# Attention: the transpose of the maxima ahead of the peak matmuls, the negation behind the first exponential, ScalarE's loop written out

**Profile.** One profiled execution on the slowest core, in us unless ns is written; L12 is line 12 of the kernel. 1 busy time (PEld: TensorE's weight loads), 2 busy tenths in 40 slices (PEclk: granted clock), 3 DMA queues, 4 the chain that ended last, 5 costly groups with the idle time before them and its releaser, 6 DMA issues. The chain is left out here.

```text
span 5963.9 us, 94576 instructions
## 1 busy us (share of the span) xinstructions
PE 5023.7 (84%) x31801; PEld 2107.7 (35%) x31801; DVE 4267.7 (72%) x4827; ACT 3457.2 (58%) x6146; POOL 1426.5 (24%) x885
## 2 busy tenths in 40 slices
PE   5776775775766999995789999999999999999955
PEld 3233233233233666662223333333333333333323
DVE  5985985985982111114568888888888888888866
ACT  5664664764742111111557777777777777777730
POOL 2844853853852000004750000000000000000014
PEclk8997997997998999997889999999999999999977
DMA  3203003003003121213321111111111111111155
GB/s 114 87 22 106 1 18 110 1 18 96 1 29 117 58 69 60 70 60 87 96 78 40 31 36 36 31 40 32 36 35 31 40 32 36 35 31 40 31 108 132
DMA packets 361993, 317.27 MB, mean 53 GB/s; under 512 B 169844, under 2 KB 330440, under 8 KB 359880
## 3 DMA queue, kind: packets, MB, share of 16 engines
q1 hardware_dynamic: 346728, 269.82, 16.5%
q0 software_dynamic: 14848, 42.09, 2.3%
HBM read 184.71 MB, written 126.55 MB: 52 GB/s over the span
## 5 line engine op out<-in xcount | busy, mean ns | idle before, releaser
L1479 DVE TENSOR_REDUCE at_mpart<-at_ps 128x1 f32<-128x1024 f32 x2080 | 2449.8, 1220 | 469.7 <-PE at_ps L1357 386.0
L1462 ACT ACTIVATE at_E<-at_ps 128x512 f32<-128x512 f32 x4096 | 2130.5, 601 | 647.3 <-PE at_ps L1369 565.5
L1369 PE MATMUL at_ps<-at_qs,at_ks 98*128 98x512 bf16 x4096 | 1257.2, 389 | 66.6 <-ACT at_E L1462 40.5
L1377 PE MATMUL at_ps<-at_E,at_vst 128*32 128x256 f32 x16400 | 1114.2, 390 | 62.8 <-ACT at_mneg L1447 58.9
L1631 POOL TENSOR_TENSOR at_f<-at_f,at_sig 128x1024 f32<-128x1024 f32 x16 | 45.1, 2830 | 2725.4 <-ACT at_sig L1624 2725.4
L1355 PE MATMUL at_ps<-at_ks,at_qs 64*128 64x512 bf16 x2080 | 662.9, 391 | 20.2 <-DVE at_mpart L1479 14.1
L1357 PE MATMUL at_ps<-at_kb,at_qb 64*128 64x512 bf16 x2080 | 662.8, 391 | 0.0
L854 POOL TENSOR_TENSOR l_work<-l_work 128x1024 f32<-128x1024 f32 x256 | 604.8, 2362 | 78.2 <-DVE l_work L863 69.4
L1369 PEld LDWEIGHTS at_ps<-at_qs,at_ks 98*128 98x128 bf16 x4096 | 316.4, 97 | 866.5 <-ACT at_E L1462 640.1
L1377 PEld LDWEIGHTS at_ps<-at_E,at_vst 128*32 128x32 f32 x16400 | 441.8, 110 | 491.2 <-ACT at_E L1462 296.6
L1098 PE MATMUL ff_ps<-ff_xt,ff_w 128*128 128x512 f32 x1280 | 557.4, 593 | 0.8 <-ACT ff_xt L1144 0.8
(11 more groups left out here) (196 smaller groups left out, 4493.5 us busy)
## 6 DMA issues: line engine op xcount, KB each, us to landing
at_ks<-kp SPq DMA_DIRECT2D x396, 64.0 KB
ff_xin<-xd SPq DMA_DIRECT2D x41, 512.0 KB, 4.4
xd<-l_zero SPq DMA_DIRECT2D x4, 5120.0 KB, 33.6
yd<-ff_yout SPq DMA_DIRECT2D x40, 512.0 KB, 3.2
at_qs<-qp SPq DMA_DIRECT2D x132, 128.0 KB
at_qb<-qp SPq DMA_DIRECT2D x132, 128.0 KB
ff_w<-in_eW SPq DMA_DIRECT2D x9, 1024.0 KB, 5.7
ot<-at_osb SPq DMA_DIRECT2D x516, 17.0 KB
```

Of the source, the lines that this page charges most:

```text
L1369: pe.matmul(S[chunk_bank(u, l)], m.ks[0:STACK + 2, j, bass.ts(kt, P)], m.qs[0:STACK + 2, j, half * QB + hf * BANK:half * QB + (hf + 1) * B ...
L1377: mm = pe.matmul(O[32 * q:32 * q + 32, :], m.vst[:, par, 2 * sl + kk, :], m.E[:, sl % 4, kk, bass.ts(q, QG)], start=(sl == 0 and kk == 0), ...
L1462: act.activation(m.E[:, sl % 4, c // 2, bass.ts(c % 2, BANK)], S[chunk_bank(u, l)], ACT.Exp, scale=SCALE).then_inc(s.ex, 1)
L1479: dve.tensor_reduce(m.mpart[:, job:job + 1], ring[n % 2].rearrange("p a b -> p (a b)"), AX_X, ALU.max).then_inc(s.ring_free, 1)
```

**Old kernel.**

| what | value |
|---|---|
| time, median of three | 5961.98 us |
| profiled execution: its own time, its span | 5965.72 us, 5963.9 us |
| TensorE (PE) busy, matmuls | 5023.7 us, 84% of the span |
| VectorE (DVE) busy | 4267.7 us, 72% |
| ScalarE (ACT) busy | 3457.2 us, 58% |
| granted TensorE clock, 2900 to 3300 us | 0.90 |
| granted TensorE clock, 3300 to 5700 us | 1.00 |
| TensorE busy in 3500 to 5500 us | 1943.57 of 2000 us |
| VectorE, ScalarE busy there | 1754.57 us, 1577.62 us |

**Computes.**

```python
q = (x @ Wq.T + bq).reshape(Bb, Nn, H, hd).transpose(0, 2, 1, 3)
k = (x @ Wk.T + bk).reshape(Bb, Nn, H, hd).transpose(0, 2, 1, 3)
v = (x @ Wv.T + bv).reshape(Bb, Nn, H, hd).transpose(0, 2, 1, 3)
scale = hd ** (-0.5)
a1 = jax.nn.softmax(jnp.einsum('bhnd,bhmd->bhnm', q1, k1) * scale, axis=-1)
x1 = jnp.einsum('bhnm,bhmd->bhnd', a1, v1)      # a2, x2: the other eight heads
```

**Change tried.** In TensorE's program the turn moves from behind the slot's two peaks to ahead of them, right behind the first three scores. In ScalarE's program the negation and the cast move from behind the slot's third exponential to behind its first. ScalarE's loop of 16 turns becomes 128 steps written out.

```diff
                         for c in range(3):
                             score(4 * sl + c, u, t, j, half)
+                        if sl == TURN_AT:
+                            pe.wait_ge(s.o_copy, t + 1)
+                            turn(t + 2)
                         for kh in range(2):
                             peak(8 * half + sl, kh, nxt, PRO + local, w())
                             local += 1
-                        if sl == TURN_AT:
-                            pe.wait_ge(s.o_copy, t + 1)
-                            turn(t + 2)
                         score(4 * sl + 3, u, t, j, half)
...
-                        if sl == TURN_AT and c == 2:
+                        if sl == TURN_AT and c == 0:
                             turn(t)

                 turn(-1, first=True)
-                with act.Fori(0, HEADS // 4) as g:
-                    for u in range(8):
-                        step(8 * g + u, u, 4 * g + u // 2)
+                for t in range(2 * HEADS):
+                    step(t, t % 8, t // 2)
                 copy_out(2 * HEADS, 0, HEADS)
```

**Forecast.** The prediction took TensorE to bound the attention stage from about 3,300 us on. It summed 45 us from the turn's new order and 20 us from the loop to 65 us: 5962 - 65 = 5897 us, 8 times in 10 between 5872 and 5925.

**Outcome.** The changed kernel takes 5870.3 us (median of 8 runs, 5861.05 to 5878.09); the kernel before, beside it, 5962.58 us (8 runs, 5955.16 to 5978.7). The profiled execution took 5877.83 us, its span is 5876.1 us.

The account below looks back on a forecast made before the run.

Parts of the forecast that it names:

- TensorE sets the pace: Attention stage, from about 3,300 us on: TensorE's matmuls follow one another almost without a gap; an ordinary slot takes 2.62 us.
- the turn slot was 0.73 us too long: TensorE's slot with the turn of the maxima: 3.35 us against 2.62 us for an ordinary slot.
- the second peak waits 0.25 us for its ring buffer in every step: Turn slot: second peak pair starts 1.23 us after the first score instead of 0.98; the change leaves these 0.25 us.
- a cost of 0.1 us that did not come: Next slot's scores: negation and cast ahead of three exponentials delay their buffers, giving back up to 0.1 us a step.
- 0.48 us that could go: Turn slot: the transpose itself and the value matmuls' wait for ScalarE's negation behind three exponentials, 0.48 us.
- 51 us before discounts: Attention stage: 0.4 us saved in each of 128 steps, 51 us, counted as 45.
- the loop's turn costs 1.5 us: ScalarE's loop, every eight steps: TensorE waits 17.0 us in some eleven turns, 1.5 us each, 24 us for 16.
- the cut to 20 us in all: Loop saving of 24 us counted as 20, since not all 14 of the first waits need be the loop's.
- the discount of 6 us for the disturbed first steps: First twenty steps: the gather and its DMA traffic disturb the pace, so 51 us is counted as 45.
- a straight program might be fetched late: ScalarE's written-out program: a 1.5 us stall every step would cost 192 us; chance of slower by over 0.3%: 0.05.
- The price named for that case: Whole kernel, if ScalarE's straight-line program is fetched late in every step: a net time of about 6045 us.
- 6 and 4 us of discounts: Cuts in the two savings: the turn's 51 us counted as 45, the loop's 24 us counted as 20.

**Why the prediction fell short.**

**The main cause.** A step has one slot in which the maxima of a later step are transposed by TensorE and negated by ScalarE (the turn slot). In the kernel before, TensorE's value matmuls in that slot waited for ScalarE, which took three exponentials ahead of the negation. Moving the transpose and the negation forward together removed that wait and brought the slot from 3.35 us to 2.72 us in odd steps (second half of a head's queries) and 2.87 us in even ones (first half). With the loop left in place this order alone took 80 steps from 1751.8 us to 1708.3, which is 70 us in 128 steps; writing ScalarE's program out took them on to 1692.5, another 25 us. 95 us by the pace, 92 us by the times.

**That TensorE sets the pace, and that the turn slot was 0.73 us too long: right.** Ordinary slots stayed at 2.62 us in the kernel after, and the gain is what that one slot lost and what the loop cost.

**That the second peak waits 0.25 us for its ring buffer in every step: wrong, and this is the step that failed; a cost of 0.1 us that did not come, told below, weighs as much.** (The ring buffers take the peaks in turn; VectorE has to reduce one before TensorE may write it again.) The prediction read one turn slot, of an even step, split its 0.73 us into 0.25 us of ring wait that would stay and 0.48 us that could go, and took this for all 128 steps. In even steps it came out: the slot lost 0.48 us (3.35 to 2.87), and the second peak still starts 1.23 us after the slot's first score (4029.74 - 4028.51), with the transpose hidden in that wait. The timeline of the kernel before, in an odd step, shows another split:

```profile
4035.80 0.82 PE L1369 MATMUL at_ps<-at_qs,at_ks 98*128 98x512 bf16 x3
...
4036.30 1.57 ACT L1462 ACTIVATE at_E<-at_ps 128x512 f32<-128x512 f32 x3
...
4036.86 0.39 PE L1355 MATMUL at_ps<-at_ks,at_qs 64*128 64x512 bf16 x1
...
4037.75 0.25 ACT L1447 ACTIVATE at_mneg<-at_ps 8x128 f32<-8x128 f32 x1
...
4038.15 1.07 PE L1377 MATMUL at_ps<-at_E,at_vst 128*32 128x256 f32 x16 [0.47 <-ACT at_mneg L1447]
...
4039.15 0.82 PE L1369 MATMUL at_ps<-at_qs,at_ks 98*128 98x512 bf16 x3
```

Here the second peak starts 1.06 us after the first score, where the even step that the prediction read had 1.23 us (4015.33 - 4014.10) and an ordinary slot 0.98: a ring wait of 0.08 us. Yet this slot is 3.35 us long as well: the value matmuls merely wait 0.47 us for the negation instead of 0.31. In the kernel before, the negation's time was set by ScalarE's own order, back to back behind three exponentials, so whatever TensorE lost earlier in the slot lay underneath that wait. (The copy-out ahead of them delayed nothing: the first exponential starts 0.50 us after the first score, 4036.30 - 4035.80, and in an ordinary slot 0.51 us.) With the transpose early and the negation left late, 80 steps took 1729.8 us, the same as with both late and the loop likewise written out.

With that wait gone, the slot's excess is what is left in TensorE's own program. In even steps this is the ring wait, 0.25 us; in odd steps the transpose takes the place of the short ring wait, and 0.10 us is left. In the kernel after, a peak's weight load waits for VectorE in every other step alone, 47 times in the 94 or 95 steps of 3500 to 5500 us:

```profile
PEld at_ps L1355 <- DVE at_mpart L1478: 12.4, 47, 0.3
```

On average 0.175 us stays, where the prediction had left 0.33, its 0.25 of ring wait and 0.08 for late exponentials. The gain is 0.73 - 0.175 = 0.555 us a step, 71 us in 128 steps, against 51 us before discounts. Of these 20 us about 10 are the ring wait and about 10 the exponentials.

**That 0.1 us would come back because three exponentials now stand behind the negation and the cast: wrong in this kernel.** In an odd step ScalarE runs seven exponentials back to back after the cast, and the next slot's peaks start 0.76 us after its first score, against 0.75 us in an ordinary slot. The cost is real when the negation comes later: with the negation early on ScalarE but the transpose late, the next slot was 0.25 us longer.

**That the loop's turn costs 1.5 us: right by the pace, by which the cut to 20 us in all was not needed.** With the loop alone put back, 80 steps took 15.8 us longer, 1.58 us a turn and 25 us in 16 turns; the times alone give 15 us, too rough to decide between 20 and 25. What the discount of 6 us for the disturbed first steps should have been stays open: the first 24 steps took 608 and 622 us in two kernels with the same pace afterwards (1729.8 us in 80 steps), a spread of more than twice the discount.

**That a straight program might be fetched late: it was not.** In the kernel after, no wait of ScalarE is put down to issue in 3500 to 5500 us, and it moved less program than the loop did, as the section on the hardware shows. The price named for that case, about 6045 us, does not follow from the prediction's own figures: 192 us on top of 5897 are 6089.

Summed with the measured sizes the prediction's own account gives 71 + 25 = 96 us. The 31 us that this has over its 65 are 20 us for the ring wait and the exponentials, 6 and 4 us of discounts, and 1 us that the loop's turns cost more than it counted. The times show 92 us; the 4 us between are within their interval.

**What to carry to other kernels.**

When two waits lie one behind the other in a slot, do not add them up: compare a slot in which the first is longer with one in which it is shorter, and if both end at the same time, only the last one counts. Once that one is removed, the next limit is what stays, and it has to be read in every kind of step: here 0.25 us in even steps and 0.10 us in odd ones, and the forecast had read an even step alone. A value that goes from one engine to another and back had to be moved forward on both here: the early transpose alone gained nothing, the early negation alone lost 0.16 us a step, both together gained 0.47 (each against the old order with the program written out). A hardware loop can cost time on the engine that waits for the looping one, 1.58 us a turn on TensorE here, even when the looping engine is idle a fifth of its time (ScalarE, 1577.62 us busy of 2000).

**What the runs showed of the hardware.**

At each of the eleven turns of its loop in 3500 to 5500 us ScalarE had no work for 1.8 to 2.1 us, and TensorE, which needed the next exponential, waited 0.9 to 1.25 us for it. In an ordinary slot ScalarE's idle time is about 0.57 us. At two of these turns the profile puts the stop down to issue, at the others to a score matmul. The timeline of the kernel before at the longest of them:

```profile
3618.02 2.06 ACT L1462 ACTIVATE at_E<-at_ps 128x512 f32<-128x512 f32 x4 [2.09 <-issue]
```

```profile
3618.68 0.39 PE L1369 MATMUL at_ps<-at_qs,at_ks 98*128 98x512 bf16 x1 [1.25 <-ACT at_E L1462]
```

One instruction queue moved more for the loop than for the program written out; the DMA queues of the kernel before and of the kernel after (packets, MB, share):

```profile
q14 instruction: 179, 1.47, 0.1%
```

```profile
q14 instruction: 115, 0.94, 0.1%
```

That is 64 packets less, four for each of 16 turns, and 4,385 instructions less over the whole kernel (94,576 to 90,191). With the loop put back it was 179 packets again. The Trainium skill, Runtime: NRT & Kernel Launch, section Instruction fetch mechanics, says that a taken branch to a page that is not held makes the sequencer fetch it before it goes on. The trace agrees with it: the stops and the extra packets go with the loop. That the stop is this fetch and nothing else, no run here shows.

Unexpected was that ScalarE also answers sooner in each slot when its program is written out. The new order with the loop, an ordinary slot, then the same slot in the kernel after:

```profile
4006.11 0.82 PE L1369 MATMUL at_ps<-at_qs,at_ks 98*128 98x512 bf16 x3
4006.62 2.06 ACT L1462 ACTIVATE at_E<-at_ps 128x512 f32<-128x512 f32 x4 [0.57 <-PE at_ps L1369]
```

```profile
4005.24 2.07 ACT L1462 ACTIVATE at_E<-at_ps 128x512 f32<-128x512 f32 x4 [0.56 <-PE at_ps L1369]
```

The first exponential starts 0.51 us after the slot's first score with the loop (4006.62 - 4006.11) and 0.43 us after it (4005.24 - 4004.81) without. In ordinary slots, 2.62 us either way, this 0.08 us is worth nothing. In the old order's turn slot ScalarE set the time, and there the slot is 3.27 us with the program written out instead of 3.35, 10 us in 128 steps. That is the difference between the 35 us that writing out saves in the old order and the 25 us in the new one. In the loop the values that ScalarE waits for are computed with the loop's counter, and written out they are constants; that this is the reason for the 0.08 us was not tried.
